# W_proj loaded together with the first 128 columns of x, group 0 of the hidden rows in two parts, tile 0 by halves over two DMA queues, and x of groups 12 to 15 loaded later

### Which function is being tuned?

```python
filt = tanh(adj * adj) * (adj > 0)
new_adj = keep the TOPK = 350 largest of each row of filt
h2 = tanh(x @ W_proj + b_proj)                 # the "hidden rows"
feat = relu(new_adj @ (h2 @ W_gcn) + b_gcn)
out = layernorm(x + feat)
```

### What does the change do?

The first load now brings W_proj with the first 128 columns of x transposed; the bias and the other 384 columns of group 0 come in a second load, on ScalarE's queue. Group 0 is projected, biased and passed through tanh in two parts (128 and 384 columns), the first ahead of tile 0's first half chunk, the second behind its second. All four chunks of tile 0 are loaded in halves; ScalarE's queue loads every second half. x of groups 12 to 15 is loaded ahead of tiles 9 and 10 instead of 7 and 8 and projected one tile later; groups 8 to 11 get bias and tanh one tile earlier, groups 12 to 15 later, and the marks of tiles 6 and 7 and of tiles 10 and 11 stand one tile earlier.

```diff
-        proj_sb = sb("proj_sb", [P, 2 * D], F32)
+        first_sb = sb("first_sb", [P, 2 * D], F32)
-        wp_sb, bias_p = proj_sb[:, 0:D], proj_sb[:, D:2 * D]
+        wp_sb, bias_p = first_sb[:, 0:D], second_sb[:, 0:D]
...
-        HIDDEN_FIRST = (0,)
-        HIDDEN_AFTER = {0: (2,), 1: (3,), 2: (4, 5), 3: (6, 7), 4: (8, 9), 5: (10, 11), 6: (12, 13), 7: (14, 15)}
-        FINISHED_BEHIND = {1: (2, 1), 4: (5, 1), 5: (6, 2), 7: (8, 2), 8: (10, 2), 9: (12, 2), 11: (14, 2)}
+        HIDDEN_AFTER = {0: (2,), 1: (3,), 2: (4, 5), 3: (6, 7), 4: (8, 9), 5: (10, 11), 7: (12, 13), 8: (14, 15)}
+        FINISHED_BEHIND = {1: (2, 1), 4: (5, 1), 5: (6, 2), 6: (8, 2), 7: (10, 2), 11: (12, 2), 12: (14, 2)}
-        AMID_HALVES = {(0, 0): 0, (3, 0): 1}
-        XT_AHEAD = {1: (2,), 2: (3,), 3: (4, 5), 4: (6, 7), 5: (8, 9), 6: (10, 11), 7: (12, 13), 8: (14, 15)}
-        FIRST_MARK = {3: 1, 4: 3, 8: 5, 10: 7, 12: 9, 14: 11, 15: 13}
-        FIRST_ADD = {5: 3, 8: 5, 10: 7, 12: 9, 14: 11, 15: 13}
+        AMID_HALVES = {(3, 0): 1}
+        FIRST_PARTS = (slice(0, D), slice(D, TC * D))
+        XT_AHEAD = {1: (2,), 2: (3,), 3: (4, 5), 4: (6, 7), 5: (8, 9), 6: (10, 11), 9: (12, 13), 10: (14, 15)}
+        FIRST_MARK = {3: 1, 4: 3, 8: 5, 9: 7, 12: 9, 13: 11, 15: 13}
+        FIRST_ADD = {5: 3, 8: 5, 9: 7, 12: 9, 13: 11, 15: 13}
...
+        def first_psum(n):
+            return turned[:, 0, D:TC * D] if n else last_acc[:, 0:D]
...
-            sp.dma_start(proj_sb[:, :], proj_consts).then_inc(proj_loaded, 16)
-            for a in range(BANKS):
-                sp.dma_start(half_chunk(0, a), adj_tiles[0, 0, :, 0, a * BANK:(a + 1) * BANK]).then_inc(halves_loaded[a], 16)
-            for c in range(1, TC):
-                load_chunk(0, c)
+            sp.dma_start(first_sb[:, :], first_consts).then_inc(first_loaded, 16)
+            for c in range(TC):
+                sp.dma_start(half_chunk(c, 0), adj_tiles[0, 0, :, c, 0:BANK]).then_inc(halves_loaded[BANKS * c], 16)
                 if c == 1:
                     load_xT(1)
...
+            def first_hidden(n):
+                act.wait_ge(first_biased, n + 1)
+                nc.scalar.activation(hid[:, 0, FIRST_PARTS[n]], hid[:, 0, FIRST_PARTS[n]],
+                                     ACT.Tanh).then_inc(first_rows, 1)
...
             def tanh_halves():
+                first_hidden(0)
...
                             filtered if last else half_filtered, 1)
+                        if (c, a) == (0, 1):
+                            first_hidden(1)
...
-            act.dma_start(hid[:, 0, :], xT_tiles[0]).then_inc(xT_loaded[0], 16)
+            act.dma_start(second_sb[:, :], second_consts).then_inc(second_loaded, 16)
+            for c in range(TC):
+                act.dma_start(half_chunk(c, 1), adj_tiles[0, 0, :, c, BANK:IB]).then_inc(halves_loaded[BANKS * c + 1], 16)
...
+            def add_first_bias(n):
+                part = FIRST_PARTS[n]
+                chunks = (part.stop - part.start) // D
+                dve.wait_ge(first_product, n + 1)
+                nc.vector.tensor_tensor(
+                    hid[:, 0, part].rearrange("p (c d) -> p c d", d=D),
+                    first_psum(n).rearrange("p (c d) -> p c d", d=D),
+                    bias_p.unsqueeze(1).broadcast_to([P, chunks, D]), ALU.add).then_inc(first_biased, 1)
...
             def square_halves():
+                add_first_bias(0)
                 for c in range(TC):
                     for a in range(BANKS):
-                        if c == 0:
-                            dve.wait_ge(halves_loaded[a], 16)
-                        elif a == 0:
-                            dve.wait_ge(chunk_loaded[c], 16)
+                        dve.wait_ge(halves_loaded[BANKS * c + a], 16)
                         last = c == TC - 1 and a == BANKS - 1
                         square(half_chunk(c, a), squared if last else half_squared)
+                        if (c, a) == (0, 1):
+                            add_first_bias(1)
                         if (c, a) in AMID_HALVES:
...
-            dve.wait_ge(proj_loaded, 16)
+            dve.wait_ge(second_loaded, 16)
...
+            def first_hidden(n):
+                part = FIRST_PARTS[n]
+                for c in range(part.start // D, part.stop // D):
+                    source = first_sb[:, D:2 * D] if c == 0 else second_sb[:, c * P:(c + 1) * P]
+                    at = c * D - part.start
+                    last = nc.tensor.matmul(first_psum(n)[:, at:at + D], source, wp_sb, start=(c in (0, 1)),
+                                            stop=(c in (0, TC - 1)), skip_group_check=True)
+                last.then_inc(first_product, 1)
...
+                        if (c, a) in ((0, 0), (1, 0)):
+                            pe.wait_ge(first_rows, c + 1)
...
-            pe.wait_ge(proj_loaded, 16)
-            for q in HIDDEN_FIRST:
-                hidden(q)
-                if q == 0:
-                    for _ in range(WARM_UP[1]):
-                        nc.tensor.matmul(counts[:, :], ones[:, 0:P], ones[:, :], start=True, stop=True)
+            pe.wait_ge(first_loaded, 16)
+            first_hidden(0)
+            pe.wait_ge(second_loaded, 16)
+            first_hidden(1)
+            for _ in range(WARM_UP[1]):
+                nc.tensor.matmul(counts[:, :], ones[:, 0:P], ones[:, :], start=True, stop=True)
...
-        "proj_consts": with_bias(L0_gnn_W_proj, L0_gnn_b_proj),
+        "first_consts": np.ascontiguousarray(np.concatenate([np.asarray(L0_gnn_W_proj), x.T[:, 0:P]], axis=1)),
+        "second_consts": np.ascontiguousarray(
+            np.concatenate([np.tile(np.asarray(L0_gnn_b_proj), (P, 1)), x.T[:, P:TC * P]], axis=1)),
```

More of the change, by code:

```diff
@@ L42, in top_k_graph_layer @@
     xT_tiles: bass.AP,
-    proj_consts: bass.AP,
+    first_consts: bass.AP,
+    second_consts: bass.AP,
     gcn_consts: bass.AP,
@@ L85, in top_k_graph_layer @@
         ident = sb("ident", [P, P], F32)
-        proj_sb = sb("proj_sb", [P, 2 * D], F32)
+        first_sb = sb("first_sb", [P, 2 * D], F32)
+        second_sb = sb("second_sb", [P, TC * D], F32)
         gcn_sb = sb("gcn_sb", [P, 2 * D], F32)
-        wp_sb, bias_p = proj_sb[:, 0:D], proj_sb[:, D:2 * D]
+        wp_sb, bias_p = first_sb[:, 0:D], second_sb[:, 0:D]
         wg_sb, bias_g = gcn_sb[:, 0:D], gcn_sb[:, D:2 * D]
@@ L132, in top_k_graph_layer @@
         passed = flat[:, 3 * half + half // 2:4 * half].bitcast(BF16)
-        proj_loaded = sem("proj_loaded")
+        first_loaded = sem("first_loaded")
+        second_loaded = sem("second_loaded")
+        first_product = sem("first_product")
+        first_biased = sem("first_biased")
+        first_rows = sem("first_rows")
         gcn_loaded = sem("gcn_loaded")
         ident_loaded = sem("ident_loaded")
-        xT_loaded = [sem(f"xT_loaded{q}") for q in range(NT)]
-        chunk_loaded = [sem(f"chunk_loaded{n}") for n in range(len(CHUNKED) * TC)]
+        xT_loaded = {q: sem(f"xT_loaded{q}") for q in range(1, NT)}
+        chunk_loaded = {(t, c): sem(f"chunk_loaded{t}_{c}") for t in CHUNKED[1:] for c in range(TC)}
         tile_loaded = [sem(f"tile_loaded{s}") for s in range(R)]
@@ L144, in top_k_graph_layer @@
         chunk_squared = sem("chunk_squared")
-        halves_loaded = [sem(f"half_loaded{a}") for a in range(BANKS)]
+        halves_loaded = [sem(f"half_loaded{n}") for n in range(TC * BANKS)]
         half_squared = sem("half_squared")
@@ L278, in load_chunk @@
             def load_chunk(t, c):
-                sp.dma_start(ring[:, t, c, :], adj_tiles[0, t, :, c, :]).then_inc(chunk_loaded[t * TC + c], 16)
+                sp.dma_start(ring[:, t, c, :], adj_tiles[0, t, :, c, :]).then_inc(chunk_loaded[t, c], 16)
             def load_tile(b, t, freed):
@@ L372, in _ @@
         def _(act):
+            def first_hidden(n):
+                act.wait_ge(first_biased, n + 1)
+                nc.scalar.activation(hid[:, 0, FIRST_PARTS[n]], hid[:, 0, FIRST_PARTS[n]],
+                                     ACT.Tanh).then_inc(first_rows, 1)
             def hidden(q, groups=1):
-                act.wait_ge(hidden_biased, q + groups)
+                act.wait_ge(hidden_biased, q + groups - 1)
                 nc.scalar.activation(hid[:, q:q + groups, :], hid[:, q:q + groups, :],
@@ L506, in _ @@
         def _(dve):
+            def add_first_bias(n):
[6 more added lines that the diff above has]
+                    bias_p.unsqueeze(1).broadcast_to([P, chunks, D]), ALU.add).then_inc(first_biased, 1)
             def add_hidden_bias(q, groups=1):
-                dve.wait_ge(hidden_product, q + groups)
+                dve.wait_ge(hidden_product, q + groups - 1)
                 if groups == 2:
@@ L535, in square_chunks @@
                 for c in range(TC):
-                    dve.wait_ge(chunk_loaded[t * TC + c], 16)
+                    dve.wait_ge(chunk_loaded[t, c], 16)
                     done = chunk_squared if c < TC - 1 else squared
@@ L793, in hidden @@
```

(12 more changed lines are left out.)

### Where does the old version spend its time?

One profiled execution on the slowest core, in us unless ns is written; L12 is line 12 of the kernel. 1 busy time (PEld: TensorE's weight loads), 2 busy tenths in 40 slices (PEclk: granted clock), 3 DMA queues, 4 the chain that ended last, 5 costly groups with the idle time before them and its releaser, 6 DMA issues.

```text
span 923.1 us, 6373 instructions
## 1 busy us (share of the span) xinstructions
PE 913.8 (99%) x2460; PEld 433.7 (47%) x2460; DVE 847.4 (92%) x459; ACT 815.5 (88%) x341; POOL 186.9 (20%) x84
## 2 busy tenths in 40 slices
PE   8999999999999999999999999999999999999997
PEld 4554444444444444444444444444444444455545
DVE  6889999999899989999899898989989898998974
ACT  6989988989898998989899699897989789996981
POOL 0000000083001900046000640008300091001901
PEclk9999999999999999999999999999999999999999
DMA  9999897889797898879888789887998879887500
GB/s 344 405 425 423 344 392 302 327 315 332 294 339 286 310 335 320 287 283 337 323 305 320 280 311 338 312 288 285 338 326 299 321 280 332 319 305 277 201 23 25
DMA packets 40897, 281.73 MB, mean 305 GB/s; under 512 B 2976, under 2 KB 19616, under 8 KB 25376
## 3 DMA queue, kind: packets, MB, share of 16 engines
q1 hardware_dynamic: 32368, 276.77, 80.1%
q10 hardware_dynamic: 8496, 4.52, 1.6%
HBM read 277.09 MB, written 4.19 MB: 305 GB/s over the span
## 4 chain that ended last, share of the span: by engine, by line
PE 89%; SPq 4%; DMA 2%; issue 1%; ACT 1%; DVE 1%; POOL 0%; POOLq 0%; DVEq 0%
PE accT L828 76%; PE accT L839 10%; SPq L279 2%; DMA ring<-adj_tiles 2%; SPq L276 2%; PE turned L873 1%; PE last_acc L839 1%; ACT ring L412 1%; DVE pair_mark L568 0%; ACT ring L416 0%; DVE ring L549 0%; PE turned L891 0%; DVE hid L514 0%; ACT hid L375 0%; POOL rstd L359 0%
## 5 line engine op out<-in xcount | busy, mean ns | idle before, releaser
L828 PE MATMUL accT<-ring,hid 128*128 128x512 f32 x1792 | 772.5, 592 | 2.3 <-ACT hid L375 1.3
L828 PEld LDWEIGHTS accT<-ring,hid 128*128 128x128 f32 x1792 | 339.0, 190 | 423.9 <-issue 420.8
L416 ACT ACTIVATE ring<-ring 128x4096 f32<-128x4096 f32 x121 | 435.6, 3617 | 26.6 <-DVE ring L519 23.6
L412 ACT ACTIVATE ring<-ring 128x4096 f32<-128x4096 f32 x84 | 303.1, 3609 | 44.7 <-DVE ring L549 41.6
L568 DVE SCALAR_TENSOR_TENSOR pair_mark<-ring 128x4096 bf16<-128x4096 f32 x60 | 265.1, 4418 | 27.9 <-issue 21.6
L519 DVE SCALAR_TENSOR_TENSOR ring<-ring 128x4096 f32<-128x4096 f32 (+2 forms) x57 | 183.2, 3222 | 11.2 <-DMA ring<-adj_tiles 10.8
L549 DVE TENSOR_SCALAR ring<-ring 128x4096 f32<-128x4096 f32 x84 | 190.1, 2285 | 0.7 <-DMA ring<-adj_tiles 0.7
L266 POOL TENSOR_TENSOR neg_mean<-moments,pool_const 128x8 f32<-128x8 f32 x7 | 15.1, 2156 | 690.6 <-DVE moments L616 690.6
L575 DVE TENSOR_TENSOR marks<-marks,pair_mark 128x4096 bf16<-128x4096 bf16 x60 | 137.5, 2292 | 2.0
L839 PE MATMUL accT<-ring,hid 128*128 128x512 f32 (+1 forms) x256 | 104.2, 540 | 0.0
L839 PEld LDWEIGHTS accT<-ring,hid 128*128 128x128 f32 x256 | 45.0, 191 | 35.5 <-issue 31.3
(11 more groups left out here) (66 smaller groups left out, 209.3 us busy)
## 6 DMA issues: line engine op xcount, KB each, us to landing
ring<-adj_tiles SPq DMA_DIRECT2D x121, 2048.0 KB, 7.8
ring<-adj_tiles SPq DMA_DIRECT2D x27, 512.0 KB, 13.9
x_sb<-x SPq DMA_DIRECT2D x8, 512.0 KB, 9.0
hid<-xT_tiles SPq DMA_DIRECT2D x15, 256.0 KB, 14.2
out<-norm_sb ACTq DMA_DIRECT2D x7, 512.0 KB, 8.6
ring<-adj_tiles SPq DMA_DIRECT2D x2, 256.0 KB, 4.1
hid<-xT_tiles ACTq DMA_DIRECT2D x1, 256.0 KB, 3.5
out<-norm_sb ACTq DMA_DIRECT2D x1, 256.0 KB, 2.3
```

Source lines behind the costliest of these rows:

```text
L412: nc.scalar.activation(ring[:, t % R, :, :], ring[:, t % R, :, :], ACT.Square).then_inc(act_squared, 1)
L416: nc.scalar.activation(ring[:, t % R, :, :], ring[:, t % R, :, :], ACT.Tanh).then_inc(filtered, 1)
L828: last = nc.tensor.matmul(accT[:, parity, a, :], hid[:, t, c * D:(c + 1) * D], ring[:, t % R, c, a * BANK:(a + 1) * BANK], start=(t == 0 a ...
```

### How long did it take before?

| | before |
|---|---|
| median of 3 runs | 925.54 us (924.32 to 925.76) |
| profiled execution | 924.88 us, span 923.1 us |
| TensorE busy | 913.8 us (99%) |
| VectorE busy | 847.4 us (92%) |
| ScalarE busy | 815.5 us (88%) |
| DMA | 281.73 MB, mean 305 GB/s |
| chain that ended last | TensorE 89%, SyncE's queue 4%, DMA 2% |
| TensorE busy in 0 to 8 us, 8 to 16 us | 5.13 us, 7.82 us |
| TensorE busy in 80 to 100 us | 19.13 us |
| TensorE busy in 100 to 120, 120 to 160, 160 to 400, 400 to 800, 800 to 900 us | all of it |

### What was predicted before the run?

TensorE, busy 99% of the span, was taken to bound the kernel. 0.8 us at the start plus 0.87 at tile 10, about 1.7 of 925.5 us, gave 923.8 us, range 922.9 to 925.2.

### Did it help?

Change in run time: -0.14%.

The changed kernel takes 923.63 us (median of 18 runs, 923.15 to 924.24) against 925.08 us of the kernel before (18 runs beside it): ratio 0.9986, 95% interval 0.998 to 0.9992. It is faster by 0.14%, about 1.4 us. The profiled execution took 923.54 us with a span of 921.7 us, 1.4 us less than the 923.1 before.

What follows compares the result with a forecast made beforehand.

Steps and rivals of the forecast that it cites:

- TensorE bounds the kernel, and what is won ahead of 160 us stays: Whole kernel: TensorE is busy 99% of the span and all of 160 to 900 us; earlier gains should reach the end.
- The wait at tile 10: TensorE waits 0.87 us ahead of tile 10, until 91.01; the change was to remove all of it.
- Tile 10 would be filtered some 2 us earlier, since tile 8 lands earlier: 1 MB of x, about 2.5 us, comes behind tile 8 and two bias additions leave; enough to absorb TensorE's earlier start too.
- The first product near 6.7 us: Kernel start: with group 0's first 128 columns done earlier, TensorE's first product starts near 6.7 instead of 7.38, gaining 0.6 to 0.7 us.
- The start as a whole, 0.8 us: Tile 0: earlier first product plus halves over two queues gain about 0.8 us, nearly all of which should stay.
- the prediction's condition: Tile 0: the first product's gain lasts only if chunk 1, for which VectorE waited 0.89 us until 8.11, comes sooner.
- The feared loss: ScalarE's five load issues and slower half-chunk packets delay first filtering 1 us, tile 7 becomes a wait: 926.5 us; no chance given.

### Why was the prediction right in sum and wrong at the first product?

The prediction named 923.8 us, a gain of 0.8 us at the start and 0.87 us at tile 10; 923.63 us was measured, a ratio of 0.9986 (0.998 to 0.9992). Beside it the kernel before took 925.08 us and not the 925.5 from which the prediction started, so the forecast gain was 1.7 us and the measured one 1.45. The main cause of the gain is the wait of TensorE at tile 10 that is gone, 1.04 of the 1.61 us by which block 1 comes earlier. Loading 1 MB of x behind tile 8 and not ahead of it is enough to take it away: with that move alone, and the projections that go with it, the kernel ran at a ratio of 0.9989 (0.9979 to 0.9998), TensorE had no wait at tile 10 and block 1 came 0.85 us earlier. It isn't the only thing that helps there: with that move alone undone in the changed kernel a wait came back (tile 10 started 0.56 us after tile 9 would have let it), block 1 came 0.59 us later than in the changed kernel and the ratio was 0.9991 (0.9982 to 1.0). The new places of bias additions and marks, and a load of tile 8 that landed earlier (clipped at 62.52 instead of 63.18), had taken a part of it too.

**TensorE bounds the kernel, and what is won ahead of 160 us stays: right.** The step in block 1 that began at 173.65 us begins at 172.04, 1.61 us earlier, and the kernel's last matmul 1.60 us earlier (915.66 against 917.26). The span fell by 1.4 us: the last store took 0.2 us longer to finish.

**The wait at tile 10: right, and a little larger than written.** The old trace shows TensorE idle for 0.87 us ahead of tile 10, and that was the term of the sum. The starts say more: tile 9's and 8's matmuls from 76.24 would have let tile 10 start at 76.24 + 13.73 = 89.97 (13.73 us for two tiles is what the chain after the change shows), and it started at 91.01. The gap was 1.04 us. The idle time in a row is shorter than the delay, because a matmul's shown duration (592 ns) is longer than the distance to the next one (430 ns). With only the five tables changed in the old kernel, and its start left as it was, the gain was 0.98 us.

**Tile 10 would be filtered some 2 us earlier, since tile 8 lands earlier: too little, and the wait named was the smaller one.** ScalarE's tanh of it started 3.65 us earlier (83.60 against 87.25). Tile 8 was clipped 3.3 us earlier (59.91 against 63.18), where the prediction had counted the 2.5 us of the moved megabyte; with that megabyte alone moved it was 2.73 us. The old trace had two waits of VectorE for loads here, 3.28 us for tile 7 and then 0.69 us for tile 8, and the prediction named the second alone. Half a megabyte of the moved x had stood ahead of tile 7 as well. With the megabyte moved VectorE waited for tile 7 until 54.98 instead of 56.93 and not for tile 8 at all, and in the changed kernel until 54.44; this last 0.54 us goes with the DMA, which runs ahead since the start. Tile 9 was then clipped 4.4 us earlier (68.77 against 73.17), since a bias addition of 1.2 us no longer stands between the two, and on ScalarE the 1.04 us tanh of hidden rows ahead of tile 10 is gone as well. This margin let TensorE keep what it had won at the start. With x left ahead of tile 8 it did not: TensorE reached tile 1 at 16.02, half a microsecond early, waited for tile 10 until 89.99, and was 0.59 us behind the changed kernel in block 1.

**The first product near 6.7 us: wrong.** It started at 7.34 against 7.38. (Three profiles with the new start have it at 7.30 to 7.51, three with the old one at 7.38 to 7.83, so a small gain may hide in the scatter; none of the six is near 6.7.) The prediction took the landing of the first half chunk from the old trace, 5.33 us, and moved only what ScalarE does behind it. But the same change set a second queue to load at the same time. In four profiles with halves on both queues VectorE's first square began at 5.80 to 6.26; in four with one queue at 4.91 to 5.33. With ScalarE's halves put back on SyncE's queue the first product did start at 6.46. So the two parts of group 0 do their work, and between these two profiles the second queue costs 0.88 us of it (7.34 less 6.46), all of it in the landing (5.84 against 4.96).

**The start as a whole, 0.8 us: too large, and for a part of the reason given.** The 0.6 to 0.7 us of the first product had been raised to 0.8 by an estimate, with no row for the rest. Measured at tile 1 it was 0.49 us. It came from the chunks behind the first product, which no longer made TensorE pause; that was the prediction's condition, that the gain lasts only if chunk 1 comes sooner. It was borne out from the other side: with one queue the first product at 6.46 still led to tile 1 at 16.51. And with both queues but group 0 in one piece tile 1 started at 17.05. So in these profiles neither the parts nor the second queue gained by themselves, and together they did; with one profile of each this is indicated and not shown. The size of it is the least certain number here: the same start of the kernel gave tile 1 at 16.07, 16.02 and, in one profile, 16.72, and the old one 16.56, 16.62 and 16.82. The means are 0.40 us apart, and the two sets overlap.

**The sum.** 0.49 at the start and 1.04 at tile 10 make 1.53 of the 1.61 us seen in block 1. The total of the prediction, 1.67, was near by luck, because a term that was too large (0.8 for 0.49) met one that was too small (0.87 for 1.04).

**The feared loss did not come.** The five load issues on ScalarE did delay its table load, from 1.21 us to 3.20, but it was over by 4.48 and the first tanh started at 5.06, held by its input. The new order on TensorE made no wait at tile 7.

### What carries over to other kernels?

Ahead of a wait that follows the DMA, look for bytes in the queue that are needed later than the tile behind them: moving 1 MB back by two tiles was worth 0.85 us by itself, and 0.59 us on top of the rest of the change, where the whole gave 1.61, with nothing computed faster. Look at the waits of the tiles ahead as well: the larger wait for a load was one tile before the one that had been named. A gain on the bounding engine must be followed to its next wait, for it lasts only where the other engines get ahead as well. And when loads are spread over a second queue, work out the first landing anew; the transfers that are wanted first now share the DMA with those wanted second.

### What did the runs show of the hardware?

Two queues moved more bytes than one in the first microseconds. From 4 to 14 us the four kernels with tile 0's halves on both queues moved 379 to 386 GB/s, the four with all of tile 0 on SyncE's queue 350 to 362. The pair that differs in nothing but the queue of four halves, in this window (columns: TensorE, its weight loads, VectorE, ScalarE, GpSimd busy, then the granted clock, the DMA's busy share and GB/s). The changed kernel:

```profile
4.00:14.00 10.00, 8.95 (x34) 5.12 (x34) 7.09 (x12) 6.70 (x12) 0.00 (x0) 1.00 1.03 386
```

and the same kernel with one queue:

```profile
4.00:14.00 10.00, 9.36 (x34) 4.67 (x33) 6.76 (x11) 6.36 (x11) 0.00 (x0) 1.00 0.98 350
```

That is 36 GB/s, 0.36 MB in 10 us, near a microsecond of loading. Most of it falls in 4 to 8 us: 356 GB/s with two queues and 275 with one, the DMA busy for 1.02 and 0.89 of that stretch. From 14 to 24 us, with the halves long loaded, the two move 404 and 406 GB/s, so it is a matter of the start alone. The Trainium skill ("DMA: Bandwidth & Descriptors", section "Issuing engines are not separate DMA queues") says that loads started by several engines run on the same 16 DMA engines and interleave, and that starting them from several saves only the issuing time. The interleaving agrees with this case: VectorE could start on the first half chunk at 4.96 with one queue and at 5.84 with two. That only issuing time is saved doesn't agree with the rates of this start; with one queue SyncE had issued all eight halves by 5.8 us, and the first half of chunk 2, issued at 3.69, could be used only at 9.86. What makes the start faster with two queues was not separated and stays open.
